# Attention, feed-forward and projections in one kernel: the filler matmuls as pairs of 64-row tiles, and TensorE's order laid out by readiness

**Profile.** The page is one execution under the profiler, slowest core; times in us unless marked ns, Lnnn a source line. Parts: engine busy times, 40 slices in busy tenths (PEclk is TensorE's granted clock), DMA queues, the critical chain, the costliest instruction groups (busy, mean ns, idle before and its releaser), DMA issues.

```text
span 2659.7 us, 118466 instructions; the slowest of 8 cores (2630.8 to 2659.7 us)
## 1 busy us (share of the span) xinstructions
PE 2467.1 (93%) x49952; PEld 1509.5 (57%) x49952; DVE 1422.6 (53%) x3298; ACT 2209.6 (83%) x2165; POOL 424.0 (16%) x506
## 2 busy tenths in 40 slices
PE   4869999999999999999999999999899999998888
PEld 2535655655565565665556666556566565665444
DVE  4434454444656665655556565565354555554466
ACT  5869999999888888888888888888789899889621
POOL 2010000001111221210212122121010111102133
PEclk9989999999999999999999999999999999999999
DMA  5361221111323333322243332331421322213444
GB/s 145 64 109 38 51 50 39 31 23 42 51 58 69 71 59 63 71 51 39 55 71 67 71 67 56 54 67 44 93 51 44 63 64 63 63 36 106 122 99 115
DMA packets 237289, 172.58 MB, mean 65 GB/s; under 512 B 203104, under 2 KB 203104, under 8 KB 236384
## 3 DMA queue, kind: packets, MB, share of 16 engines
q0 software_dynamic: 37648, 108.30, 16.1%
q1 hardware_dynamic: 198544, 56.69, 13.4%
q10 hardware_dynamic: 576, 0.02, 0.0%
HBM read 115.95 MB, written 33.55 MB: 56 GB/s over the span
## 4 chain that ended last, share of the span: by engine, by line
PE 85%; ACT 5%; issue 4%; DMA 3%; DVE 2%; DVEq 1%; POOL 1%; POOLq 0%; ACTq 0%; SPq 0%
PE psO L842 18%; PE psF L878 17%; PE psB L821 12%; PE psF L874 9%; PE psA L821 9%; PE psF L897 8%; PE psF L913 7%; ACT s_pbuf L1105 4%; DMA s_xr<-x 1%; PE psF L906 1%; PE psF L919 1%; PE psA L823 1%; DMA s_aoT<-s_tok 0%; DMA s_tok<-s_xns 0%; ACT s_xns L1113 0%
## 5 line engine op out<-in xcount | busy, mean ns | idle before, releaser
L1105 ACT ACTIVATE s_pbuf<-psB,s_negb 128x1024 bf16<-128x1024 f32 x1024 | 1141.3, 1115 | 295.8 <-PE psO L842 273.3
L1105 ACT ACTIVATE s_pbuf<-psA,s_negb 128x1024 bf16<-128x1024 f32 x1024 | 1134.8, 1108 | 15.5 <-PE psA L823 15.4
L842 PE MATMUL psO<-s_vaug,s_pbuf 64*128 64x65 bf16 x32768 | 688.3, 191 | 27.4 <-DVE s_osum L1005 18.1
L842 PEld LDWEIGHTS psO<-s_vaug,s_pbuf 64*128 64x128 bf16 x32768 | 657.4, 95 | 53.1 <-issue 30.6
L878 PE MATMUL psF<-s_tok,s_wset 128*128 128x512 bf16 x1992 | 524.7, 387 | 11.2 <-issue 4.8
L821 PE MATMUL psB<-s_qt,s_kt 64*128 64x256 bf16 x2048 | 398.6, 275 | 57.8 <-ACT s_pbuf L1105 48.1
L821 PE MATMUL psA<-s_qt,s_kt 64*128 64x256 bf16 x2048 | 389.0, 270 | 33.1 <-issue 4.4
L823 PE MATMUL psB<-s_qt,s_kt 64*128 64x256 bf16 x2048 | 400.2, 275 | 0.0
L823 PE MATMUL psA<-s_qt,s_kt 64*128 64x256 bf16 x2048 | 395.8, 273 | 0.0
L821 PEld LDWEIGHTS psB<-s_qt,s_kt 64*128 64x128 bf16 x2048 | 116.1, 94 | 398.0 <-issue 373.8
L878 PEld LDWEIGHTS psF<-s_tok,s_wset 128*128 128x128 bf16 x1992 | 163.1, 98 | 241.3 <-issue 112.0
(11 more groups left out here) (183 smaller groups left out, 2135.5 us busy)
## 6 DMA issues: line engine op xcount, KB each, us to landing
s_xr<-x POOLq DMA_DIRECT2D x48, 512.0 KB, 4.8
mid<-s_xr POOLq DMA_DIRECT2D x32, 512.0 KB, 3.2
s_tok<-x SPq DMA_DIRECT2D x16, 512.0 KB, 20.4
s_xr<-mid POOLq DMA_DIRECT2D x16, 512.0 KB, 4.1
y<-s_xr POOLq DMA_DIRECT2D x16, 512.0 KB, 4.2
s_tok<-mid POOLq DMA_DIRECT2D x16, 512.0 KB, 6.3
y<-s_tok POOLq DMA_DIRECT2D x16, 512.0 KB, 3.5
s_wset<-wq_a POOLq DMA_DIRECT2D x16, 256.0 KB, 3.8
```

What stands on the lines that cost most here:

```text
L842: mm = q.matmul(psO[:, r * 512 + a * 65:r * 512 + (a + 1) * 65], pbuf[64 * r:64 * r + 64, o:o + 128], vaug[64 * r:64 * r + 64, v0 + hh * 6 ...
L1105: q.activation(pbuf[:, (n % RING) * 1024:(n % RING + 1) * 1024], psS[n % 2][:, :], AF.Exp, bias=negb[:, c % 4:c % 4 + 1], scale=0.125).the ...
```

**Starting point.**

- time, median of 3 runs (lowest, highest): 2664.5 us (2657.9, 2929.48)
- the profiled execution, its own time: 2661.26 us
- span of its slowest core (of all eight): 2659.7 us (2630.8 to 2659.7)
- mean granted clock of TensorE on the cores, share of full speed: 0.983 to 0.990
- TensorE busy (PE): 2467.1 us, 93%
- ScalarE busy (ACT): 2209.6 us, 83%
- VectorE busy (DVE): 1422.6 us, 53%
- GpSimd busy (POOL): 424.0 us, 16%
- chain that ended last: PE 85%, ACT 5%, issue 4%, DMA 3%, DVE 2%

**Task.**

```python
# _layernorm, jax.nn.softmax, jax.lax.top_k as usual; 16 heads of 64
def attention(x, Wq, Wk, Wv, Wo):          # twice, with weights a and b
    q, k, v = heads(x @ Wq), heads(x @ Wk), heads(x @ Wv)
    attn = softmax(einsum('bqhd,bkhd->bhqk', q, k) / sqrt(64))
    return einsum('bhqk,bkhd->bqhd', attn, v).reshape(b, s, 1024) @ Wo
def ffn(x):                                # base product, and 8 experts of rank 16, the top 2 weighted
    result = einsum('bsd,od->bso', x, base_w) + base_b
    ax = einsum('bsd,edr->bser', x, lora_A)
    logits = einsum('bsd,ed->bse', x, router_w) + router_b
    w = softmax(where(logits < top_2nd(logits), -1e9, logits))
    return result + 2.0 * einsum('bse,bseo->bso', w, einsum('bser,ero->bseo', ax, lora_B))
x = x + attention_a(layernorm(x)); x = x + ffn(layernorm(x))
x = x + attention_b(layernorm(x)); x = x + ffn(layernorm(x))
```

**Change tried.** The scheduler runs in "lanes". A filler job (`q`, `k`, `v`, `wo`, `ffn`) is split by the contraction: its products over rows 0 to 63 run in one slot, those over rows 64 to 127 in the next, into the same PSUM bank. In a slot TensorE issues in turns the lower half of a new job and the upper half of the one before, so two jobs in two banks are under way. An upper half waits on a new semaphore, `half_done`, for its lower half. The small jobs `bound` and `ax` go into the two banks of the score buffer that is about to be written (`aside`), as pairs of 64-row tiles whose halves VectorE adds. No matmul between head and tail uses all 128 rows.

The order is no longer in turns of two: `next_work` takes score, `pv` or one part of filler, by the scheduler's own clocks of the engines. VectorE's `blk` is split into `sum`, which frees the PSUM of `pv`, and `heads`, which can come later; `free` holds small VectorE work back where a PSUM bank or a `sum` comes soon. The loads of `basew` and `wow`, 4 MB each in float32, are cut in four and start at steps 16 apart, from step 72 on.

```diff
--- before.py
+++ after.py
@@ -32,23 +32,39 @@
+PARTS = {"q": 8, "k": 8, "v": 8, "wo": 8, "ffn": 9}
+PER_PART = {"q": 1, "k": 1, "v": 4, "wo": 1, "ffn": 1}
+ASIDE = ("bound", "ax")
...
-EVICT = {"q": 770, "k": 770, "v": 740, "bound": 450, "hT": 1050, "wo": 740, "ax": 360, "ffn": 740}
+EVICT = {"q": 770, "k": 770, "v": 740, "bound": 450, "hT": 1050, "wo": 740, "ax": 600, "ffn": 740}
 TAKES = {"stats": 1750, "rstd": 500, "norm": 920, "route": 1000, "rexp": 300, "axw": 1050, "most": 750,
-         "tb": 700, "bo": 2300, "bb": 2300, "blk": 1700, "xload": 6000, "xstore": 0, "xtail": 8000}
+         "tb": 700, "bo": 2300, "bb": 2300, "sum": 900, "heads": 900, "xload": 9000, "xstore": 0, "xtail": 8000}
 BY = {"stats": "vector", "rstd": "gpsimd", "norm": "vector", "route": "vector", "rexp": "scalar",
-      "axw": "vector", "most": "vector", "tb": "vector", "bo": "gpsimd", "bb": "gpsimd", "xload": "dma",
+      "axw": "vector", "most": "vector", "tb": "vector", "heads": "vector", "bo": "gpsimd", "bb": "gpsimd", "xload": "dma",
       "xstore": "dma", "xtail": "dma", "aoT": "turn", "x2T": "turn", "axT": "turn", "xT": "turn"}
 SCALAR_NORM = 1050
 
 TURN_TAKES, TURN_LANDS = 1500, 4000
 
 
-TURNS = (2, 2, 2, 2)
-PROJ_END = 62
-PACE = (330, 590, 590, 590)
+TURN = 2
+PROJ_END = (54, 62, 62, 62)
+LANES = (True, True, True, True)
+PACE = (360, 600, 600, 600)
 MOST = (500, 850, 850, 850)
+SLACK, BEHIND, AHEAD, RUN = 300, 1500, 2000, 2000
+HUNGRY = (9000, 350, 350, 350)
...
+    def lane_bank(self):
+        if self.half:
+            return 1 - self.jobs[self.half].bank
+        return min((0, 1), key=self.bank_free)
+    def bank_free(self, b):
+        return self.done[self.in_bank[b]] if b in self.in_bank else 0
+    def begin_slot(self, item):
+        if item:
+            self.halves[item] = len(self.halves) + 1
+            bank = self.lane_bank()
+            self.jobs[item] = Job(bank, "vector", self.in_bank.get(bank))
+            self.in_bank[bank] = item
+        self.slot = [item, self.half, 0, max(PARTS[i[0]] for i in (item, self.half) if i)]
+        self.half = item
+    def parts(self, n):
+        lower, upper, c, total = self.slot
+        for i in range(c, c + n):
+            lo = lower if lower and i < PARTS[lower[0]] else None
+            up = upper if upper and i < PARTS[upper[0]] else None
+            self.order.append(("part", (lo, up, i)))
+            self.rowtiled = True
+            takes = max(PER_PART[j[0]] * COST[j[0]] for j in (lo, up) if j)
+            self.clock["tensor"] += takes
+            self.spent += takes
+            if up and i == PARTS[up[0]] - 1:
+                self.end_job(up)
+        self.slot[2] = c + n
+        if c + n == total:
+            self.slot = None
...
+    def aside(self, item, n):
+        self.jobs[item] = Job(2 + 2 * (n % 2), "vector", self.sided.get(n), step=n)
+        kind = item[0]
+        self.clock["tensor"] += max(0, self.idle(n))
+        self.order.append(("mm", (kind, item[1:], 0, PIECES[kind])))
+        self.clock["tensor"] += PIECES[kind] * COST[kind]
+        self.sided[n] = item
+        self.end_job(item)
...
     def free(self, item):
 
-        return engine_of(item) != "vector" or self.clock["vector"] <= self.clock["tensor"] + 150
+        if engine_of(item) != "vector":
+            return True
+        now, end = self.clock["tensor"], max(self.clock["tensor"], self.clock["vector"]) + TAKES[item[0]]
+        if self.clock["vector"] > now + 150:
+            return False
+        if self.slot and self.slot[1] and end > now + 1.6 * 216 * (self.slot[3] - self.slot[2]) + SLACK:
+            return False
+        return self.lane is None or self.next_pv % 8 < 6 or end <= now + 1000
...
+    def place_aside(self, n, proj, late=0):
+        if n >= STEPS or self.idle(n) > late:
+            return
+        for item in proj + [i for tile in self.todo[:self.window] for i in tile]:
+            if item[0] in ASIDE:
+                t = self.ready(item)
+                if t is not None and t <= self.clock["tensor"] + late:
+                    self.clock["tensor"] = max(self.clock["tensor"], t)
+                    self.remove(item, proj)
+                    self.aside(item, n)
+                    return
...
+        f_at, item = None, None
+        if self.slot:
+            f_at = now
+        else:
+            tiles, first = self.candidates(proj)
+            behind = self.proj_total - jobs_cost(proj) < proj_target
+            tiles = sorted(tiles, key=lambda c: max(c[0], now))
+            if first and (behind or not tiles or tiles[0][0] > now) and (not tiles or first[0] <= max(now, tiles[0][0])):
+                f_at, item = first
+            elif tiles:
+                f_at, item = tiles[0]
+        due = self.spent < line + (RUN if self.slot else 0)
+        fill = f_at is not None and f_at <= now
+        hungry = self.clock["scalar"] - now < HUNGRY[self.lane] and (self.lane == 0 or self.spent > line - BEHIND)
+        if p_at is not None and p_at <= now and (m % 8 > 5 or m < n - 2):
+            self.pv(m)
+        elif fill and due and not (hungry and s_at is not None and s_at <= now):
+            self.work(item)
+        elif s_at is not None and s_at <= now:
+            self.score(n)
+        elif p_at is not None and p_at <= now:
+            self.pv(m)
+        elif fill and self.spent < line + AHEAD:
+            self.work(item)
+        else:
+            late = [t for t in (s_at, p_at, f_at if self.spent < line + AHEAD else None) if t is not None and t > now]
+            self.clock["tensor"] = min([now + 100] + late)
+    def work(self, item):
+        if not self.slot:
+            self.take(item, self.proj)
+        self.parts(1)
...
+        while proj or waits(self.half) or self.slot and waits(self.slot[1]):
+            self.place_small()
+            self.place_proj_small(proj)
+            self.place_aside(n, proj, late=1000)
+            if self.slot:
+                self.parts(min(2, self.slot[3] - self.slot[2]))
+                continue
...
+            elif self.half:
+                self.begin_slot(None)
...
+def place_loads(s, n, tiles, pieces):
+    if n % 24 == 0 and tiles:
+        s.todo.append(tiles.pop(0))
+    if n >= 64 and n % 16 == 8 and pieces:
+        s.add(*pieces.pop(0))
...
+            if LANES[p]:
+                s.lane = p
+                while s.next_score < end:
+                    n = s.next_score
+                    i = n % 64
+                    if s.new_step:
+                        s.new_step = False
+                        if p == 0:
+                            place_loads(s, n, tiles, pieces)
+                        if p == 3 and h == 7 and i % 8 == 0:
+                            place_tails(s, tails)
+                    s.next_work(PACE[p] * (64 * h + i), proj, proj_total * min(1.0, i / PROJ_END[p]))
+                if h < 7 or p < 3:
+                    s.finish(proj, after, end)
+                if h == 7 and p < 3:
+                    s.finish_tiles(end)
+                if h == 7:
+                    s.finish([], None, end)
+                    s.lane = None
+                    s.banks, s.turn = (0, 1), 0
...
+        def piece(r, kind, c, m):
+            half = slice(64 * r, 64 * r + 64)
+            ps = bank[jobs[(kind,) + c].bank]
+            first, last = r == 0 and m == 0, r == 1
+            if kind == "v":
+                p, h, g = c
+                tt, cc = m // 8, m % 8
+                return q.matmul(ps[:, tt * 128:(tt + 1) * 128], xT_view(p)[half, 4 * g + tt, cc, :],
+                                wset[h % 2][half, 2048 + cc * 128:2048 + (cc + 1) * 128], start=first,
+                                stop=last and cc == 7, tile_position=(64 * r, 0), skip_group_check=True)
+            if kind in ("q", "k"):
+                p, h, g = c
+                w0 = {"q": 0, "k": 1024}[kind] + m * 128
+                return q.matmul(ps.rearrange("p (t j) -> p t j", t=4), wset[h % 2][half, w0:w0 + 128],
+                                xT_view(p)[half, 4 * g:4 * g + 4, m, :], start=first, stop=last and m == 7,
+                                tile_position=(64 * r, 0), skip_group_check=True)
+            p, t, f = c
+            if kind == "wo":
+                x, weights = aoT_at(p, t), wow
+            else:
+                x, weights = x2T_at(p, t), basew
+            if m < 8:
+                x = x[half, m * 128:(m + 1) * 128]
+                weights = weights[half, m * 1024 + f * 512:m * 1024 + (f + 1) * 512]
+            else:
+                x, weights = axwT_at(p, t)[half, :], bstw[half, f * 512:(f + 1) * 512]
+            return q.matmul(ps, x, weights, start=first, stop=last and m == PIECES[kind] - 1,
+                            tile_position=(64 * r, 0), skip_group_check=True)
...
+            elif name == "part":
+                lower, upper, i = at
+                if lower and i == 0:
+                    bank_free(jobs[lower])
```

(146 more changed lines are left out.)

149 lines of the change are left out of this document (112 added, 37 removed).

**Outcome.** Slower: a run takes 7.7% more time than it did.

| | before | after |
|---|---|---|
| time, median (lowest, highest) | 2661.3 us (2657.9, 2929.48) | 2866.81 us (2860.64, 2942.39) |
| ratio, 95% interval | | 1.0775 [1.0758, 1.0792] |
| span of the slowest core | 2659.7 us | 2865.2 us |
| PE busy | 2467.1 us, 93% | 2446.5 us, 85% |
| ACT busy | 2209.6 us, 83% | 2227.0 us, 78% |

The account below looks back on a forecast made before the run. The prediction took TensorE to bound passes 1 to 3 and ScalarE pass 0. It summed 2664.5 - 140 - 60 - 35 + 50 to about 2480 us, with a range of 2400 to 2590 us.

Parts of the forecast that it names:

- a term put at nothing: In the sum to 2480 us: no cost for slots waiting on a bank's eviction, which appeared only in the slower case.
- Half-row pairs keep TensorE's rate: Passes 1 to 3: a pair over 512 columns needs about 0.22 us, as much as a full-row matmul does.
- The changes between row forms go, minus 140 us: Passes 1 to 3: 0.18 us falls away in each of 768 turns of two steps, minus 140 us.
- Ordering by readiness wins back half of the other waits, minus 60 us: Passes 1 to 3: issuing work by readiness recovers about half of the remaining waits, minus 60 us.
- Pass 0 gains 35 us from the loads in quarters: Pass 0: quartered loads remove most of VectorE's 21.9 us and TensorE's 17.2 us waits; with fewer gaps, minus 35 us.
- Each slot waits 0.1 us for its own lower half, plus 50 us: Some 480 slots: each waits an estimated 0.1 us for its own lower half's semaphore, plus 50 us.
- The way to slower: Lower halves wait for eviction, some 0.8 us in 480 uncovered slots: plus 380 us, near 2860; slower by over 2%: 0.05.
- the scheduler's clocks are too short: Follow-up theory: order by readiness uses too short latencies, so TensorE stops at unready exponentials; correcting them gives 2600 to 2700 us.

**Why the prediction was wrong.**

The prediction was a gain of about 180 us, to 2480 us; the changed kernel took 2866.8 us against 2661.3. **The main cause is the rule on PSUM banks that the pairs bring.** A slot, the run of paired halves, works on two jobs in two banks, and the kernel has two banks for filler. With whole rows one job filled one bank while VectorE evicted the other. With pairs both are in use until the slot ends, and the next slot can start only when VectorE has emptied one. In one slot's end in the trace that is 0.48 us from the job's last matmul to the eviction, 0.69 us of eviction, and 0.26 us to the next filler matmul: 1.4 us, and 1.59 us is the median over the slots. TensorE has scores and `pv` for a part of it only. Putting only this rule into the kernel before, one filler bank in place of two and no half-row filler, made it 12.3% slower (ratio 1.1227 [1.1186, 1.1268]). With VectorE evicting 128 of the 512 columns in passes 1 to 3, and leaving out the rest, the changed kernel took 73 us less and the kernel before 3 us less.

**The step that failed is a term put at nothing**: the sum holds 50 us for the wait for a job's own lower half and nothing for the wait for the bank's eviction, as if the order could cover it. The waits that the forecast let fall by 60 us rose by 366 us.

- *Half-row pairs keep TensorE's rate* (0.22 us for a pair over 512 columns): right. Parts follow each other every 0.215 us, also when one job's tile has 512 columns and the other's four times 128.
- *The changes between row forms go, minus 140 us*: right in kind and too small. They cost 191 us before (1978 of them in the order, 0.10 us each) and nothing after. The Trainium skill names this in "TensorEngine Tiling (Array Packing)", Key Properties: a change of tiling mode drains TensorE. The traces agree with 0.10 us a change, and a kernel with the new order but filler jobs on whole rows, which has 4088 of them, lost 391 us to them.
- *Ordering by readiness wins back half of the other waits, minus 60 us*: this failed with it. The waits beside the form changes rose from 255 to 621 us. The ordering by readiness is not what made them: with the same rule of ordering and one whole-row job at a time they were 266 us. The gain looked for did not come there either, and that kernel took 2855.2 us, since the finer order changes the row form twice as often.
- *Pass 0 gains 35 us from the loads in quarters*: the 17.2 us stall behind the x tile did go, but a step of pass 0 went from 1.10 to 1.17 us, about 35 us over 512 steps the other way. With the loads, the new pace and the split of the vector work, but the old order and no pairs, a step of pass 0 took 1.13 us and the kernel 2654.3 us, ratio 0.9985: no gain to speak of.
- *Each slot waits 0.1 us for its own lower half, plus 50 us*: these waits were 4 us in all, as scores and `pv` mostly lie between.
- *The way to slower*: the prediction named the eviction that no order covers, with 0.8 us in 480 slots and 2860 us, and gave 5% to slower by over 2%. That is the mechanism that was measured, though it shows elsewhere than at the bank, and that 2860 is so near to 2866.8 us is in part luck: the 380 us were added to a sum whose other terms were each off by some 35 to 60 us. Only 97 us are waits for a bank directly; 318 us are scores and `pv` that wait for an exponential. In the 1.2 us without filler at one slot's end in the trace TensorE had two scores and two `pv`, 0.94 us, and the next of either needs ScalarE, at 1.01 us a step. The filler that could not run there runs later, and meanwhile ScalarE waits: 491 us for scores, against 289 us for scores and `pv` before. Nearly all of this idle time (476 of 493 us; before, on its slowest core, 276 of 305 us) lies at steps whose score came behind filler although its buffer was free. It is not that the filler comes in longer pieces: in the order 89 scores come behind 1.6 us of filler or more, as many as before.

The Trainium skill names this pressure in "TensorEngine Tiling (Array Packing)", Gotcha 1: PSUM Pressure: "Different row tiles write to different PSUM banks". This kernel is written so, and gives the two jobs of a slot the two filler banks; no run here shows what one bank for both would do.

That the scheduler's clocks are too short (0.335 us from a score to its exponential, where the trace has 0.55) was a rival cause. With them set to the measured values the kernel took 2863.6 us: no difference.

The balance of the changed kernel against the one before, between the first score and the last `pv`: 191 us of form changes less, 46 us of work in slots with one side empty and the like more, 366 us of waits more, together 221 us longer (2679 against 2458 us, one core of each; the whole kernels differ by 205.5 us). Open is how the 366 us divide between the banks and smaller things. About 90 us of them were given to no wait that the trace names, and the small jobs in the score buffers cost at least 20 us. What pairs would give with a third filler bank was not tried, as all eight banks are in use. Nor was an order in which the upper half of a job, whose bank waits for no eviction, starts alone while the other bank is emptied. So what is shown is the price of two banks under slots whose two halves begin together.

**What to carry to other kernels.**

Count the PSUM banks before pairing row tiles: a pair holds two accumulators at once, so two banks under pairs that begin and end together are worth what one is under whole rows, and no filler runs during an eviction. The time between the end of one slot and the first matmul that may use its bank, here 1.4 us, times the number of slots, here 594, is the most that it can cost, an estimate of 830 us. What other work covers comes off: here the waits rose by 366 us. Hold that against the price of the form changes, here 0.10 us each. And a finer order is no gain by itself where each change between attention and filler costs something: cost it by counting the changes.

**What was not expected of the hardware.**

A row group runs four 128-column matmuls of one job while the other row group runs one of 512 columns, with parts at 0.215 to 0.220 us, as if all were of one size.

The time from the first matmul of a score to its exponential looks like a second surprise and is none: where ScalarE was idle it was mostly 0.745 us in the kernel before and 0.55 us in the changed one. The exponential of step n also waits for the `pv` of step n-3, which frees its buffer. In 694 of 710 such cases before, that `pv` was behind the score, and in nearly all of them the exponential started 0.29 us after the `pv`'s last matmul. In the changed kernel the `pv` always came ahead of the score. So the 0.55 us belong to the score, and the rest to the order.
